# Edge products of a graph network layer: float32 with 64 contracted rows instead of bf16 parts with 128

## What was changed

Each tile becomes one float32 matmul with 64 contracted rows: the sorted half takes rows 0 to 63 of the attributes and the weights, the other half rows 64 to 127. One load of 128 rows brings the attributes of both halves. All splitting on DVE and ACT, and the split of the weights ahead of the stage, is gone. Evictions on ACT and DVE are cut into halves of two tiles, each with its own signal; POOL may scatter two tiles as soon as their half is there. The two metadata columns are copied ahead of the first half.

```diff
-        nc.tensor.matmul(cols, firsts, high(wf[:, :], n), start=True, stop=False, skip_group_check=True)
-        nc.tensor.matmul(cols, firsts, high(wr[:, :], n), start=False, stop=False, skip_group_check=True)
-        nc.tensor.matmul(cols, firsts, low(wf[:, :], n), start=False, stop=False, skip_group_check=True)
-        nc.tensor.matmul(cols, thirds, high(wx[:, :], n), start=False, stop=False, skip_group_check=True)
-        return nc.tensor.matmul(cols, thirds, wz[:, :], start=False, stop=True, skip_group_check=True)
...
             def staged(j, q):
-                n = j * BLOCK_QUADS + q
+                n, width = j * BLOCK_QUADS + q, LAYERS * FEAT
+                slot = n % ATTR_SLOTS
+                pe.wait_ge(attr_loaded[slot], (n // ATTR_SLOTS + 1) * 16)
                 for kind, (taken, filled) in enumerate(((es_taken, es_filled), (ep_taken, ep_filled))):
-                    pe.wait_ge(attr_mid, n * 4 + (2 * kind + 2))
-                    pe.wait_ge(attr_low, n * 2 + (kind + 1))
-                    pe.wait_ge(taken, n + 1)
-                    for t in range(QUAD):
-                        ins = terms_of(attr_t[kind][n % ATTR_SLOTS], t, bank(kind * BLOCK_QUADS + t, LAYERS * FEAT))
-                    ins.then_inc(filled, 1)
+                    rows_of = slice(kind * EDGE_FEAT, (kind + 1) * EDGE_FEAT)
+                    for half in range(2):
+                        pe.wait_ge(taken, half_of(n, half))
+                        for t in range(2 * half, 2 * half + 2):
+                            ins = nc.tensor.matmul(bank(kind * BLOCK_QUADS + t, width),
+                                                   attr_x[rows_of, slot, t * P:(t + 1) * P], wf[rows_of, :],
+                                                   start=True, stop=True, skip_group_check=True)
+                        ins.then_inc(filled, 1)
```

```diff
@@ ACT, in each step
-                if n + 1 < LAYER_QUADS:
-                    second_part(n + 1, 0)
                 if j >= 1:
                     act.wait_ge(scattered[q], j * 16 * QUAD)
-                act.wait_ge(es_filled, n + 1)
-                nc.scalar.activation(stage_s[:, q, :, 0:LAYERS * FEAT],
-                                     ps[:, 0:QUAD * BANK_COLS].rearrange("p (t c) -> p t c", t=QUAD)[:, :, 0:LAYERS * FEAT],
-                                     ACT.Copy).then_inc(es_taken, 1)
                 c = j * BLOCK_TILES + q * QUAD
                 nc.scalar.activation(stage_s[:, q, :, LAYERS * FEAT:LAYERS * FEAT + 2], meta_u[:, c:c + QUAD, :],
-                                     ACT.Copy).then_inc(es_staged, 1)
-                if n + ATTR_SLOTS < LAYER_QUADS:
-                    load_attr(act, n + ATTR_SLOTS, 0)
-                if n + 1 < LAYER_QUADS:
-                    second_part(n + 1, 1)
+                                     ACT.Copy)
+                for half in range(2):
+                    tiles = slice(2 * half, 2 * half + 2)
+                    act.wait_ge(es_filled, half_of(n, half))
+                    nc.scalar.activation(stage_s[:, q, tiles, 0:LAYERS * FEAT],
+                                         ps[:, 0:QUAD * BANK_COLS].rearrange("p (t c) -> p t c", t=QUAD)
+                                         [:, tiles, 0:LAYERS * FEAT], ACT.Copy).then_inc(es_taken, 1)
@@ POOL
-                        pool.wait_ge(es_staged, j * BLOCK_QUADS + q + 1)
                         for t in range(QUAD):
+                            if t % 2 == 0:
+                                pool.wait_ge(es_taken, half_of(j * BLOCK_QUADS + q + 1, t // 2))
@@ DVE, in each step
-                shape = [P, QUAD, LAYERS, FEAT]
+                shape = [P, 2, LAYERS, FEAT]
                 dve.wait_ge(ep_stored[n % 2], 16 * (n // 2 + 1))
-                dve.wait_ge(ep_filled, n + 1)
-                nc.vector.tensor_tensor(
-                    stage_p[:, n % 2, :].rearrange("p (l t d) -> p t l d", l=LAYERS, t=QUAD),
...
+                for half in range(2):
+                    tiles = slice(2 * half, 2 * half + 2)
+                    dve.wait_ge(ep_filled, half_of(n, half))
+                    nc.vector.tensor_tensor(
+                        stage_p[:, n % 2, :].rearrange("p (l t d) -> p t l d", l=LAYERS, t=QUAD)[:, tiles],
...
@@ DVE, ahead of the stage and in each step: gone
-            step(nc.vector.tensor_tensor(wr[:, :], wf[:, :], high(wf[:, :], width), ALU.subtract))
...
-            split_attr(0)
-                split_attr(1)
-                    if n + 2 < LAYER_QUADS:
-                        split_attr(n + 2)
@@ loads of the attributes
-            eng.dma_start(attr_t[kind][slot][0:EDGE_FEAT, :],
-                          attr[b * EDGE_FEAT:(b + 1) * EDGE_FEAT, q * QUAD * P:(q + 1) * QUAD * P]
-                          ).then_inc(attr_loaded[kind][slot], 16)
+            eng.dma_start(attr_x[:, slot, :], attr[j * P:(j + 1) * P, q * QUAD * P:(q + 1) * QUAD * P]
+                          ).then_inc(attr_loaded[slot], 16)
```

More of the change, by code:

```diff
@@ L141, in build @@
         wf = sb("wf", [P, LAYERS * FEAT])
-        wr = sb("wr", [P, LAYERS * FEAT])
-        wx = sb("wx", [P, LAYERS * FEAT])
-        wz = sb("wz", [P, LAYERS * FEAT], bf16)
         eb_all = sb("eb_all", [P, LAYERS, FEAT])
@@ L200, in build @@
         relT = sb("relT", [P, 2, P], f16)
-        scratch_end = z_sum[:, 2 * SORT_TILES + 2000:]
         rows = sb("rows", [P, BLOCK_QUADS, QUAD * FEAT])
@@ L233, in build @@
         attr_x = sb("attr_x", [P, ATTR_SLOTS, QUAD * P])
[L234 to L238, removed]
         rest_s = attr_x[:, 0:2, :]
@@ L297, in build @@
         weights_loaded = sem("weights_loaded")
-        attr_loaded = [[sem(f"attr_loaded{kind}{n}") for n in range(ATTR_SLOTS)] for kind in range(2)]
+        attr_loaded = [sem(f"attr_loaded{n}") for n in range(ATTR_SLOTS)]
         ident_zero = sem("ident_zero")
@@ L313, in build @@
         es_taken = sem("es_taken")
-        es_staged = sem("es_staged")
         scattered = [sem(f"scattered{n}") for n in range(BLOCK_QUADS)]
@@ L318, in build @@
         ep_stored = [sem(f"ep_stored{n}") for n in range(2)]
[L319 to L322, removed]
         meta_loaded = sem("meta_loaded")
@@ L407, in groups, with half_of, load_attr @@
             return [slice(g * GROUP, min((g + 1) * GROUP, NODE_TILES)) for g in range(GROUPS)]
-        def load_attr(eng, n, kind):
-            b, q, slot = 2 * (n // BLOCK_QUADS) + kind, n % BLOCK_QUADS, n % ATTR_SLOTS
-            eng.dma_start(attr_t[kind][slot][0:EDGE_FEAT, :],
-                          attr[b * EDGE_FEAT:(b + 1) * EDGE_FEAT, q * QUAD * P:(q + 1) * QUAD * P]
-                          ).then_inc(attr_loaded[kind][slot], 16)
+        def half_of(n, half):
+            return 2 * n + half + 1
+        def load_attr(eng, n):
+            j, q, slot = n // BLOCK_QUADS, n % BLOCK_QUADS, n % ATTR_SLOTS
+            eng.dma_start(attr_x[:, slot, :], attr[j * P:(j + 1) * P, q * QUAD * P:(q + 1) * QUAD * P]
+                          ).then_inc(attr_loaded[slot], 16)
         def load_slices(eng, table, n, part):
@@ L434, in _ @@
             for n in range(ATTR_SLOTS):
-                for kind in range(2):
-                    load_attr(sp, n, kind)
+                load_attr(sp, n)
             def staged(j, q):
                 n = j * BLOCK_QUADS + q
-                sp.wait_ge(ep_filled, n + 1)
+                sp.wait_ge(es_filled, half_of(n, 1))
+                sp.wait_ge(ep_filled, half_of(n, 1))
                 if n + ATTR_SLOTS < LAYER_QUADS:
-                    load_attr(sp, n + ATTR_SLOTS, 1)
-                sp.wait_ge(ep_taken, n + 2)
+                    load_attr(sp, n + ATTR_SLOTS)
+                sp.wait_ge(ep_taken, half_of(n + 1, 1))
                 sp.dma_start(ep[j * P:(j + 1) * P, :].rearrange("p (l c) -> p l c", l=LAYERS)
@@ L563, in _ @@
                 sp.wait_ge(ep_stored[1], 16 * (LAYER_QUADS // 2 + 1))
-                sp.wait_ge(attr_mid, 4 * LAYER_QUADS)
                 for q in range(BLOCK_QUADS):
@@ L613, in _ @@
                 sp.dma_start(x_in, x[0:NODES_PAD, :].rearrange("(t p) d -> p t d", p=NT)).then_inc(xin_loaded, 16)
[L614 to L617, removed]
+                for slot in range(ATTR_SLOTS):
+                    sp.wait_ge(attr_loaded[slot], 16)
                 with sp.Fori(0, LAYERS) as l:
@@ L706, in _ @@
                     load_slices(act, x, n, part)
[L708 to L719, removed]
             act.wait_ge(weights_loaded, 16 * 8)
@@ L952, in _ @@
             step(nc.vector.memset(ones_b[:, :], 1.0))
-            for semaphore, value in ((es_taken, 1), (ep_taken, 1), (ep_stored[0], 16), (ep_stored[1], 16),
+            for semaphore, value in ((es_taken, 2), (ep_taken, 2), (ep_stored[0], 16), (ep_stored[1], 16),
                                      (g_filled, BLOCK_QUADS), (s_added, BLOCK_QUADS), (s_done, BLOCK_QUADS),
@@ L956, in _ @@
                 dve.sem_inc(semaphore, value)
[L958 to L969, removed]
```

(46 more changed lines are left out.)

## What the kernel has to compute

```python
for k in range(N_LAYERS):
    e = edge_vector @ edge_W[k] + edge_b[k]          # (53125 x 64) @ (64 x 128)
    msg = jax.nn.relu(x[src] + e)
    agg = jax.ops.segment_sum(msg, dst, num_segments=n)
    z = (1.0 + eps[k]) * x + agg
    h = z @ W1[k] + b1[k]
    ...
    x = h @ W2[k] + b2[k]
    x = jax.nn.relu(_layer_norm(x, ln_g, ln_b))
```

## The kernel as it stood

| what | value |
| --- | --- |
| time, three executions | 1689.82, 1686.68, 1679.48 us |
| span of the profiled execution | 1314.0 us |
| PE busy / DVE busy / POOL busy / ACT busy | 1201.3 / 1049.1 / 886.4 / 686.1 us |
| HBM traffic | 234 GB/s over the span |
| scatters of the sorted half (L668) | 208, 1107 ns each |

### Its profile

The page is one execution under the profiler, slowest core; times in us unless marked ns, Lnnn a source line. Parts: engine busy times, 40 slices in busy tenths (PEclk is TensorE's granted clock), DMA queues, the critical chain, the costliest instruction groups (busy, mean ns, idle before and its releaser), DMA issues.

```text
span 1314.0 us, 36511 instructions
## 1 busy us (share of the span) xinstructions
PE 1201.3 (91%) x13740; PEld 1016.8 (77%) x13740; DVE 1049.1 (80%) x2020; ACT 686.1 (52%) x1303; POOL 886.4 (67%) x842
## 2 busy tenths in 40 slices
PE   3999999999996899999996899999996899999995
PEld 1555555555566899999986889999985898999994
DVE  8889988899877899998977566767666658788887
ACT  2665666666644466656552344444442434545543
POOL 0555666678777777777725777777762777777770
PEclk8999999999997899999997899999997999999997
DMA  8687888888988888888884777777766677788771
GB/s 181 236 275 259 282 293 284 294 292 266 320 268 266 263 246 251 247 250 245 242 265 139 209 217 228 228 224 228 231 199 181 176 226 211 238 242 250 240 215 35
DMA packets 253577, 310.09 MB, mean 236 GB/s; under 512 B 53837, under 2 KB 170623, under 8 KB 253415
## 3 DMA queue, kind: packets, MB, share of 16 engines
q1 hardware_dynamic: 205646, 212.37, 52.3%
q0 software_dynamic: 33280, 82.06, 19.9%
q10 hardware_dynamic: 14489, 13.40, 4.1%
HBM read 200.17 MB, written 107.55 MB: 234 GB/s over the span
## 4 chain that ended last, share of the span: by engine, by line
PE 46%; POOL 24%; issue 15%; DVE 11%; DMA 4%; ACT 1%; DVEq 0%; ACTq 0%; SPq 0%
POOL rows L652 20%; PE ps L1582 17%; PE ps L1609 6%; PE ps L1599 5%; POOL srt_dram L668 4%; PE ps L1553 3%; PE ps L1555 3%; PE ps L1554 3%; PE ps L1556 3%; PE ps L1557 3%; DMA rows<-table_dram,src_i 3%; DVE terms L966 1%; PE ps L1633 1%; DVE terms L1124 1%; DVE hot_stage L1142 1%
## 5 line engine op out<-in xcount | busy, mean ns | idle before, releaser
L652 POOL DMA_INDIRECT rows<-table_dram,src_i x416 | 431.9, 1038 | 182.0 <-issue 176.8
L668 POOL DMA_INDIRECT srt_dram<-region,pos_i x208 | 230.2, 1107 | 149.2 <-ACT region L738 62.9
L652 POOL DMA_INDIRECT rows<-x_dram,src_i x208 | 222.1, 1068 | 63.4 <-issue 63.4
L1582 PE MATMUL ps<-xs,early_words 125*128 125x128 bf16 x2720 | 253.4, 222 | 10.9 <-issue 10.9
L1582 PE MATMUL ps<-xs,region 125*128 125x128 bf16 x2584 | 242.5, 223 | 11.0 <-issue 10.8
L1582 PE MATMUL ps<-xr,early_words 125*128 125x128 bf16 x1360 | 243.6, 221 | 0.0
L1582 PE MATMUL ps<-xr,region 125*128 125x128 bf16 x1292 | 232.9, 222 | 0.0
L1582 PEld LDWEIGHTS ps<-xs,early_words 125*128 125x128 fp8e4 x2720 | 219.5, 99 | 11.3 <-issue 11.1
L1582 PEld LDWEIGHTS ps<-xs,region 125*128 125x128 fp8e4 x2584 | 209.6, 99 | 11.4 <-issue 11.1
L748 ACT ACTIVATE terms<-terms 128x512 f32<-128x512 f32 x156 | 97.4, 625 | 217.5 <-DVE terms L1220 217.4
L1609 PE MATMUL ps<-hot_p,terms 128*128 128x64 f32 x1248 | 170.5, 281 | 12.9 <-issue 12.3
(11 more groups left out here) (194 smaller groups left out, 2565.8 us busy)
## 6 DMA issues: line engine op xcount, KB each, us to landing
ep_dram<-terms SPq DMA_DIRECT2D x52, 768.0 KB, 4.4
terms<-srt_dram SPq DMA_DIRECT2D x156, 256.0 KB
terms<-ep_dram SPq DMA_DIRECT2D x156, 256.0 KB
early_words<-hotrow_dram SPq DMA_DIRECT2D x156, 104.0 KB
region<-kept_dram SPq DMA_DIRECT2D x13, 576.0 KB
early_words<-kept_dram SPq DMA_DIRECT2D x13, 576.0 KB
region<-kept_dram SPq DMA_DIRECT2D x13, 560.0 KB
early_words<-kept_dram SPq DMA_DIRECT2D x13, 560.0 KB
```

Source lines behind the costliest of these rows:

```text
L652: pool.indirect_dma_start(rows[:, q, t * FEAT:(t + 1) * FEAT], None, source, bass.IndirectOffsetOnAxis(ap=src_i[:, c:c + 1], axis=0),).the ...
L668: pool.indirect_dma_start(srt, bass.IndirectOffsetOnAxis(ap=pos_i[:, c:c + 1], axis=0), stage_s[:, q, t, :], None).then_inc(scattered[q], 16)
L1582: ins = nc.tensor.matmul(bank(q)[:, c:c + FEAT], hot_g[v % 2][0:SLICE, h, at:at + P], x_part(part, FIRST[t] + k), start=k == 0 and part == ...
```

## Forecast, written ahead of the run

The prediction took the stage to be bound by PE, which was busy without a gap. Savings of 32 us, 4 us and 4 us summed to 40 us, giving 1647 us, with a range of 1620 to 1695.

## On the chip

Faster: a run takes 3.4% less time than it did.

The kernel after took 1623.99 us (median of four executions, 1613.36 to 1635.6), the kernel before 1683.08 us beside it. The ratio is 0.9659, 95% interval 0.9595 to 0.9723; measured a second time, beside other executions of before, it was 0.9611 (0.9543 to 0.9679), 1623.17 us against 1682.49 us. So the change saves 59 us, 3.4 to 3.9%.

The account below looks back on a forecast made before the run.

Parts of the forecast that it names:

- 32 from 36 steps: In the 36 steps without gathers, DMA at 320 GB/s allows 5.75 us a step, giving back about 0.9 us each, 32 us.
- 4 from 16: In the 16 steps sharing POOL with gathers, already near POOL's own pace, some 4 us come back.
- 4 from an earlier start: Ahead of the stage, splits that leave DVE bring the start of the first scatter some 4 us forward.
- The layers wait for POOL's last scatter: At the stage's end, layers wait for POOL's last scatter, so less of PE's 78 us reaches the end.
- POOL waited only 62.9 us for staged tiles: In POOL's stage, waits for staged tiles total 62.9 us, all that a faster PE can remove there.
- A float32 tile takes 0.64 us, a step 5.15 us: On PE in the stage, two records of 0.32 us make a 0.64 us tile, 5.15 us a step instead of 6.65.
- Evictions of half of 1755 ns fit beside PE: On DVE and ACT in the stage, work is lost and evictions of half of 1755 ns fit beside PE.
- The other side: PE with half its rows is granted 1.2 GHz, a step takes 10.3 us, about 1850 us; slower by over 1%: 0.19.

Follow-up runs that it names:

- second profile of before: The kernel before, unchanged, profiled once more in another execution: time 1711.51 us, span 1709.6 us.

## Afterwards

### Why the prediction held in its range, and where its steps missed

The main cause first. The change shortens what PE, DVE and ACT do for each step, so that POOL, whose last scatter the layers wait for, stands waiting for staged tiles for 30.8 us instead of 89.2. The first of 208 scatters is issued 7.8 us sooner, the last 67 us sooner (426.1 to 358.9 us), and the kernel is 59 us faster (1683.08 to 1623.99). The rest of POOL's stage, its own scatters and gathers, took 299.4 us before and 298.4 us after; the DMA engines' share rises from 0.81 to 0.89. Two parts carry the gain, and each alone brings less. Without the split of the attributes on DVE and ACT and with one load for both halves, but with five bf16 matmuls a tile and whole evictions, the kernel took 0.9853 of before; with the float32 matmuls put in on top, 0.9731; with the evictions in halves as well, 0.9659 and 0.9611 in two measurements. The float32 matmuls put alone into the kernel before took 0.9939. With a single bf16 matmul a tile it was 0.9585, so nearly all that PE could give has been had. Whether POOL's own pace or the DMA engines set the limit that is left was not separated by a run: with that single matmul the engines were 93% busy, and POOL waited for 21.2 of 325.4 us.

Forecast was 1647 us (range 1620 to 1695), as a sum of 40 us: 32 from 36 steps, 4 from 16, 4 from an earlier start. The direction and the range held; the saving came to 59 us. In the second profile of before and the first of after the same three terms are 36.0, 23.4 and 7.8 us, so the term that was mis-sized is that of the 16 steps. Point by point:

- **"The layers wait for POOL's last scatter", so its shift is the saving.** Right: 67 us there, 59 us in the time, and what follows it took 1283.5 us before and 1274.8 us after.
- **"POOL waited only 62.9 us for staged tiles, and this is all that a faster PE can remove."** As a bound it held: 58.4 us went, from 89.2 to 30.8. But it was read from an execution in which PE had hardly a pause (busy 317 of 320 us) and the last scatter came at 404.3 and not 426.1 us. That the first profile wasn't ordinary could be seen: its span was 1314.0 us and no timed execution of it was below 1675 us. The difference was taken for time outside the span. Against this first profile the last scatter of after is 45 us sooner, near the 40 forecast; the other 22 us are about what the forecast lacks.
- **The 16 steps that share POOL with gathers are near POOL's own pace and give some 4 us.** This is the step that missed. In the second profile of before they took 139.3 us, with pauses of PE, DVE and ACT that the first profile (122.0 us) did not have, and after 115.8 us: 23.4 us less. The 139.3 us are of one profile; with the float32 matmuls alone put into the kernel before, these steps took 120.8 us, and in every other profile between 114 and 133 us. What made the pauses stays open.
- **A float32 tile takes 0.64 us, a step 5.15 us.** The length of one record was right: with 128 rows eight records took 2.74 us with the drain, 0.32 us each if the prediction's estimate of 0.165 us is taken off, and a step of 16 took 5.33 us at full clock. With 64 rows it missed the overlap: records of rows 0 to 63 and of rows 64 to 127 run side by side where one half follows the other. A step between two waits took 4.24 us at full clock, and 16 records took 2.8 us where PE had no gap (45 records from 28 to 36 us). The Trainium skill, "TensorEngine Tiling (Array Packing)", section "Key Properties", says that different tiles of the array can execute weight loads and matmuls in parallel. By that rule the two row groups overlap. The trace agrees where PE has no gap (2.8 us, about half of 5.33), and in part only where a step stands between two waits (4.24 us), as there four tiles of one group come before four of the other.
- **DMA allows a step of 5.75 us, by 1.84 MB at 320 GB/s, so 0.9 us of each of the 36 steps without gathers comes back, 32 us.** Nearly right. Counted at POOL's scatters, such a step took 6.93 us in the second profile of before and 5.93 us after: 1.0 us a step, 36.0 us in all. The rate was not 320 GB/s: the DMA engines reached 339 to 360 GB/s in full stretches, but only 306 to 307 GB/s over 40 to 360 us.
- **The missing split ahead of the stage brings the first scatter 4 us forward.** It was 7.8 us, 37.5 to 29.7. With whole evictions in the kernel after it came at 31.1 us, so about 1.4 us of this are the halves.
- **"Evictions of half of 1755 ns fit beside PE."** They took 954 ns each, more than the half of 878. With whole evictions in the kernel after, the last scatter came at 370.6 us instead of 358.9 or 355.7; the forecast gave the halves no term of their own.
- **The other side, a clock of 1.2 GHz for PE with half its rows in use, about 1850 us.** The clock did fall, from 0.98 to 0.75 in the stage. Put into the kernel before, the 64-row float32 matmuls ran at a granted clock of 0.50 from 33 to 329 us without a gap, and little gain was left: ratio 0.9939, last scatter at 427.5 us. The same matmuls on 128 rows ran at 0.98, ratio 0.9838, last scatter at 392.1 us. The price was wrong: a step at half clock took 7.3 us and not 10.3, as the records of the two row groups ran side by side. And in the kernel after 128 rows did not change the time (0.9607 against 0.9611), since there PE is no longer what the stage waits for most. The Trainium skill, "TensorE: Matmul & The Clock Gate", section "What's actually happening", says that the default state is throttled and activity releases the throttle. In the kernel before with 64 rows, the 296 us without a gap at 0.50 show that gapless matmuls did not release it, while in the kernel after gapless matmuls on the same 64 rows ran at 1.00 from 28 to 36 us. So the trace agrees in part only.

What stays open: why the clock of the 64-row matmuls alternates between its levels in the kernel after (mean 0.75) and stays at the lower one for 300 us in the kernel before; why the first profile of before was of so fast an execution; what PE, DVE and ACT waited for in the pauses of the others; and whether POOL or the DMA engines bound the stage after the change. None was shown by a run.

### What to carry to other kernels

When the span of a profile and the timed executions differ by a fifth, the profile is of another kind of execution, and waits read from it are bounds for that one only: profile again before a sum is built on it. A busy engine that is the bound in a stage is worth at most what the next bound leaves; cut its work to almost nothing in an experiment to see how far that is (here one bf16 matmul a tile brought the last scatter only from 358.9 to 355.2 us). Then add up what the engine that ends the stage does by itself: POOL's own 298 to 304 us were the same in the kernels before and after and with that single matmul, and only its waits could go. And when a matmul is moved to fewer contracted rows, read the granted clock of the stretch along with the instruction's length: here the same matmuls, put alone into the kernel before, were worth 1.6% on 128 rows and 0.6% on 64.

### What the runs showed of the hardware

- Float32 matmuls of 64 contracted rows, put into the kernel before, ran without a gap and were granted 1.2 GHz (0.50) for nearly 300 us; the same on 128 rows had gaps and were granted 2.4 GHz in most of it (0.98). In the kernel after, gapless matmuls on 64 rows were granted 2.4 GHz (1.00) from 28 to 36 us.
- Float32 matmuls on rows 0 to 63 and on rows 64 to 127 ran side by side where one group of four tiles followed the other: at full clock 16 records took 4.24 us between two waits and 2.8 us where PE had no gap, where 16 times 0.32 us is 5.12 and the same on 128 rows took 5.33; at half clock, in the kernel before, they took 7.3 us, where twice 5.12 is 10.2.
- The DMA engines moved up to 360 GB/s in a stretch of 33 us with scatters, stores and loads mixed, where the fullest stretch of before, also at a share near 1, had 320.
